# A ring of six single accumulator banks in place of three pairs, in a decoder layer on one core

### What is the reference?

```python
# scan, width 512, 16 states
h = a_t[:, :, None] * a_base * h + b_t[:, None, :] * x_t[:, :, None]
y_t = jnp.einsum('bdn,bn->bd', h, c_t)
...
# both attentions: 16 heads of depth 16; the second one is causal
scores = jnp.einsum('bhqd,bhkd->bhqk', q, k) / hd ** 0.5
attn = jax.nn.softmax(scores, axis=-1)
o = jnp.einsum('bhqk,bhkd->bhqd', attn, v)
...
# mixture: 8 experts of width 1024, the two best of each token
mid = jax.nn.gelu(jnp.einsum('bsd,edf->bsef', h2, e_w1) + e_b1, approximate=False)
eo = jnp.einsum('bsef,efd->bsed', mid, e_w2) + e_b2
moe = jnp.einsum('bse,bsed->bsd', w, eo)
return moe + a
```

### What does the change do?

Each of the six banks is now an entry of its own. A product takes one bank, or two neighbours of a pair if it is listed in `PAIRS`, is a score of more than 512 keys, or is the mixture's accumulator. A single product goes first where its bank is free earliest, then to a bank whose neighbour is in use. The exponentials go over one bank, one head at a time (512 to 1024 instructions); maxima cover at most one bank where keys number 512 or fewer (480 to 704 instructions). The plan's steps are cut finer: a step waits for room of its own size right before it fills, and the two attention passes can alternate after each bank. Some small products are laid closer together so that they fit one bank. The plan's figure for `m_decay` goes from 3.2 to 2.7.

```diff
+PAIRS = ("m_in", "m_z", "m_A", "m_rep", "m_zT", "m_U", "m_J", "x_turn", "s_turn", "r_turn", "neg_rows", "e_bias", "back")
...
-        self.idle = [(i, None, 0.0) for i in range(3)]
+        self.idle = {bank: (None, 0.0) for bank in range(6)}
...
-    def room(self):
-
-        return min((free for _, _, free in self.idle), default=0.0)
-
-    def take(self, *key):
-        slot, before, free = min(self.idle, key=lambda at: at[2])
-        self.idle.remove((slot, before, free))
-        self.clock.at["pe"] = max(self.clock.at["pe"], free)
-        use = self.uses[key] = Use(slot, before)
+    def places(self, size):
+
+
+        if size == 1:
+            return [(self.idle[k][1], k ^ 1 in self.idle, k) for k in self.idle]
+        return [(max(self.idle[k][1], self.idle[k + 1][1]), True, k) for k in (0, 2, 4)
+                if k in self.idle and k + 1 in self.idle]
+
+    def room(self, size=1):
+
+        return min((free for free, _, _ in self.places(size)), default=NEVER)
+
+    def take(self, size, *key):
+        now = self.clock.at["pe"]
+        free, _, bank = min(self.places(size), key=lambda at: (max(at[0], now), at[1], at[0]))
+        self.clock.at["pe"] = max(now, free)
+        before = [self.idle.pop(k)[0] for k in range(bank, bank + size)]
+        use = self.uses[key] = Use(bank, size, [u for u in before if u is not None])
         return use
...
-    def through(self, side, *item):
-
+    def through(self, side, *item, after=0.0):
+
+
+        size = 2 if item[0] in PAIRS else 1
+        yield 0.0, lambda: max(after, self.room(size))
         self.add(*item)
-        self.fill(PE_US[item[0]], *item)
+        self.fill(size, PE_US[item[0]], *item)
         return self.evict(side, OUT_US[item[0]], *item)
...
-            per = 4 if keys <= BANK // 2 else 2 if keys <= BANK else 1
+            per = 2 if keys <= BANK // 2 else 1
             for j0 in range(0, HG, per):
                 yield t, j0, per, keys
 
     def first_pass(self, b, s, n):
-        behind = None
-
-        def max_of(at):
-            self.add("max", *at)
-            return self.evict("dve", 0.2 + at[5] * at[6] / 1000, *at)
-
         for t, j0, per, keys in self.groups(s, n):
             at = ("first", b, s, n, t, j0, per, keys)
+            size = 1 if keys <= BANK else 2
+            yield 0.0, lambda: self.room(size)
             self.add(*at)
-            self.fill(per * (keys / 2400 + 0.06 * (s == SELF)), *at)
+            self.fill(size, per * (keys / 2400 + 0.06 * (s == SELF)), *at)
             self.firsts.setdefault((b, s, n), []).append(at)
-            if behind is not None:
-                max_of(behind)
-            behind = at
-            yield per * keys / 500, self.room()
-        max_of(behind)
+            self.add("max", *at)
+            self.evict("dve", 0.15 + per * keys / 1000, *at)
+            yield per * keys / 500, 0.0
...
-        behind, ready = None, 0.0
+        behind, ready, laid = None, 0.0, 0.0
         for i in used:
             a = max(BLOCKS[s][i][0] - q0, 0) if s == SELF else 0
-            for j0 in range(0, HG, 2):
-                self.pt_base[b, s, n, i, j0] = self.pts
-                self.pts += 1
-                at = ("second", b, s, n, i, j0)
+            for j in range(HG):
+                if j % 2 == 0:
+                    self.pt_base[b, s, n, i, j] = self.pts
+                    self.pts += 1
+                yield 0.0, lambda: self.room()
+                at = ("second", b, s, n, i, j)
                 self.add(*at)
-                self.fill(2 * ((QW - a) / 2400 + 0.06), *at)
-                ready = self.evict("act", 0.2 + 2 * (QW - a) / 1250, *at)
+                self.fill(1, (QW - a) / 2400 + 0.06, *at)
+                ready = self.evict("act", 0.18 + (QW - a) / 1250, *at)
+                yield (QW - a) / 500, 0.0
             if behind is not None:
+                yield 0.0, laid
                 self.values_of(b, s, n, *behind)
-            behind = i, a
-            yield 4 * (QW - a) / 500, max(ready - 0.9, self.room())
-        yield 0, ready
+            behind, laid = (i, a), ready
+        yield 0.0, laid
         self.values_of(b, s, n, *behind)
...
-            if use.before is not None:
-                queue.wait_ge(evicted[use.before.side], use.before.evicted)
+            for before in use.before:
+                queue.wait_ge(evicted[before.side], before.evicted)
...
-                nc.scalar.activation(pt[0:ksz, index % 4, :, a:QW],
-                                     pair(use).rearrange("p (j k) -> p j k", j=2)[0:ksz, :, a:QW],
+                nc.scalar.activation(pt[0:ksz, index % 4, j % 2, a:QW], banks(use)[0:ksz, a:QW],
                                      ACT.Exp, scale=SCALE).then_inc(evicted["act"], 1)
```

More of the change, by code:

```diff
@@ L211, in prepare @@
         yield 1.5, done
-        done = self.work("dve", 2.4, "m_fold", b, q, 1)
-        yield 2, self.room()
+        self.work("dve", 2.4, "m_fold", b, q, 1)
+        yield 2, 0.0
     def scan(self, b, q):
[L216 to L220, removed]
+        spread = yield from self.through("dve", "m_rep", b, q)
+        yield 1, 0.0
+        turned = yield from self.through("act", "m_zT", b, q)
+        yield 1, spread
+        yield from self.through("dve", "m_G", b, q)
         yield 3, turned
@@ L223, in scan @@
             weights = self.work("pool", 2.3, "m_W", b, q, p)
-            done = self.through("dve", "m_U", b, q, p)
+            done = yield from self.through("dve", "m_U", b, q, p)
             yield 2.5, done
@@ L228, in scan @@
             done = self.work("dve", 1.75, "m_H", b, q, p)
[L229 to L237, removed]
+            yield 1.5, done
+            done = yield from self.through("act", "m_J", b, q, p)
+            yield 2.5, done
+            yield from self.through("dve", "m_y", b, q, p)
+            done = self.clock.run("dve", 0.7)
+            yield 2, 0.0
+        yield from self.through("dve", "m_out", b, q, after=done)
+        yield 2, 0.0
     def quarters(self, b, first, last):
@@ L337, in split @@
             at = (b, s, which, h, c)
-            done = self.through("act", "split", *at)
+            done = yield from self.through("act", "split", *at)
             yield 3, done
@@ L354, in values @@
         for n in blocks:
-            self.through("act", "values", b, s, n)
-            yield 2, self.room()
+            yield from self.through("act", "values", b, s, n)
+            yield 2, 0.0
             self.store_late()
@@ L365, in join_cross @@
         yield 2, done
-        done = self.through("dve", "x_turn", b, h)
+        done = yield from self.through("dve", "x_turn", b, h)
         yield 2, done
         if h == 0:
-            done = self.through("act", "x_ctx", b)
+            done = yield from self.through("act", "x_ctx", b)
             yield 1, done
@@ L401, in join_self @@
         yield 1.5, turned
-        done = self.through("dve", "s_turn", b, h)
+        done = yield from self.through("dve", "s_turn", b, h)
         yield 3, done
@@ L414, in join_mixture @@
         yield 2, done
-        done = self.through("dve", "r_turn", b, h)
+        done = yield from self.through("dve", "r_turn", b, h)
         yield 2, done
@@ L418, in join_mixture @@
         self.clock.run("dve", 1.4, self.clock.run("act", 1.3, done))
-        yield 2, self.room()
-        done = self.through("dve", "logits", b, h)
+        yield 2, 0.0
+        done = yield from self.through("dve", "logits", b, h)
         yield 2, done
@@ L423, in join_mixture @@
         yield 4, done
-        done = self.through("dve", "w_turn", b, h)
+        done = yield from self.through("dve", "w_turn", b, h)
         self.add("w_store", b, h)
         yield 2, done
-        self.through("dve", "e_bias", b, h)
-        yield 1, self.room()
+        yield from self.through("dve", "e_bias", b, h)
+        yield 1, 0.0
     def after_done(self, b, *needs):
@@ L452, in first_stream @@
             yield 0.0, lambda: self.fetched.get((b, u), NEVER)
-            steps = sum(1 for _ in self.groups(s, n))
+            steps = 2 * sum(1 for _ in self.groups(s, n))
             for i, step in enumerate(self.first_pass(b, s, n)):
@@ L472, in second_stream @@
             need = self.after_done(b, ("rows", u + 1), ("end", u - 1))
-            yield 0.0, lambda: max(need(), self.rows_ready.get((b, s, n), 0.0), self.room())
-            steps = sum(1 for k0, _ in BLOCKS[s] if s == CROSS or k0 < n // G * QW + QW)
+            yield 0.0, lambda: max(need(), self.rows_ready.get((b, s, n), 0.0))
+            steps = (2 * HG + 1) * sum(1 for k0, _ in BLOCKS[s] if s == CROSS or k0 < n // G * QW + QW)
             for i, step in enumerate(self.second_pass(b, s, n)):
@@ L562, in steps @@
                     yield 0, done
-                    self.through("dve", "back", b, m % CH)
+                    yield from self.through("dve", "back", b, m % CH)
     def end_of_attentions(self, b):
```

(72 more changed lines are left out.)

116 lines of the change are left out of this document (58 added, 58 removed).

### What does the profiler show before the change?

The page is one execution under the profiler, slowest core; times in us unless marked ns, Lnnn a source line. Parts: engine busy times, 40 slices in busy tenths (PEclk is TensorE's granted clock), DMA queues, the critical chain, the costliest instruction groups (busy, mean ns, idle before and its releaser), DMA issues.

```text
span 3883.6 us, 48831 instructions
## 1 busy us (share of the span) xinstructions
PE 3429.3 (88%) x19713; PEld 2424.1 (62%) x19713; DVE 2114.3 (54%) x3890; ACT 1332.9 (34%) x1854; POOL 741.4 (19%) x601
## 2 busy tenths in 40 slices
PE   4678878899997888889999789889999978789998
PEld 3555554478876555457888555446888744437887
DVE  4555455556765455555666455655566444544554
ACT  1123433443322433343332243334333243343332
POOL 0021110012222130002322203001223213002331
PEclk9778987999998899899999899999999989898999
DMA  2011111011112121001111212010111122111211
GB/s 64 0 34 43 50 29 36 13 44 49 55 43 83 43 58 33 24 24 42 55 54 53 72 35 62 25 36 29 51 55 54 56 62 66 34 28 52 63 60 44
DMA packets 126083, 175.79 MB, mean 45 GB/s; under 512 B 19908, under 2 KB 88662, under 8 KB 125846
## 3 DMA queue, kind: packets, MB, share of 16 engines
q1 hardware_dynamic: 125858, 172.67, 15.3%
HBM read 148.47 MB, written 24.15 MB: 44 GB/s over the span
## 4 chain that ended last, share of the span: by engine, by line
PE 67%; DVE 11%; issue 3%; ACT 2%; SPq 1%; DMA 1%; POOL 0%; DVEq 0%; ACTq 0%; POOLq 0%
PE PS L1272 18%; PE PS L1286 18%; PE PS L930 6%; DVE mx L1776 5%; PE PS L1192 5%; PE PS L1171 4%; PE PS L1139 2%; PE PS L1220 2%; PE PS L1208 1%; PE PS L1050 1%; PE PS L1012 1%; PE PS L1036 1%; PE PS L1154 1%; PE PS L1200 1%; ACT pt L1406 1%
## 5 line engine op out<-in xcount | busy, mean ns | idle before, releaser
L1286 PE MATMUL PS<-mid,w 128*128 128x512 f32 x3072 | 780.0, 390 | 0.0
L1437 ACT ACTIVATE mid_in<-PS,eb 128x512 f32<-128x512 f32 x512 | 353.2, 690 | 983.6 <-PE PS L1272 983.5
L1286 PEld LDWEIGHTS PS<-mid,w 128*128 128x128 f32 x3072 | 578.4, 188 | 121.5
L1406 ACT ACTIVATE pt<-PS 128x1024 f32<-128x1024 f32 (+4 forms) x512 | 421.2, 861 | 458.8 <-PE PS L1174 233.3
L1776 DVE TENSOR_REDUCE mx<-PS 128x4 f32<-128x616 f32 (+5 forms) x480 | 448.0, 960 | 182.9 <-PE PS L1143 134.2
L1919 DVE CAST mid<-mid_in 128x512 fp32r<-128x512 f32 x512 | 228.0, 445 | 573.4 <-ACT mid_in L1437 572.7
L1921 DVE TENSOR_TENSOR mid<-mid_in,mid 128x512 fp32r<-128x512 f32 x512 | 378.9, 740 | 17.6
L2037 POOL TENSOR_TENSOR w<-w_in,w 128x512 fp32r<-128x512 f32 x128 | 214.7, 1679 | 825.3 <-ACT w L1429 825.3
L1171 PE MATMUL PS<-qs,keys 99*128 99x512 bf16 (+4 forms) x1024 | 287.2, 368 | 94.3 <-DVE mx L1776 52.5
L1139 PE MATMUL PS<-keys,qs 96*128 96x154 bf16 (+4 forms) x1280 | 264.1, 321 | 111.6 <-issue 62.0
L1139 PEld LDWEIGHTS PS<-keys,qs 96*128 96x128 bf16 x1280 | 108.5, 107 | 253.6 <-issue 96.0
(11 more groups left out here) (243 smaller groups left out, 5142.3 us busy)
## 6 DMA issues: line engine op xcount, KB each, us to landing
w_in<-in_L_ffn_e_w SPq DMA_DIRECT2D x128, 256.0 KB, 2.8
w1a_in<-in_L_ffn_e_w SPq DMA_DIRECT2D x64, 256.0 KB, 3.0
w1b_in<-in_L_ffn_e_w SPq DMA_DIRECT2D x64, 256.0 KB, 3.1
keys<-k_store SPq DMA_DIRECT2D x48, 192.0 KB, 3.2
raw<-w_store SPq DMA_DIRECT2D x32, 256.0 KB, 3.5
oT<-w_store SPq DMA_DIRECT2D x32, 256.0 KB, 3.4
xq_store<-parts SPq DMA_DIRECT2D x16, 384.0 KB, 3.4
qs<-xq_store SPq DMA_DIRECT2D x32, 192.0 KB, 3.4
```

The source lines that it names most:

```text
L1286: m = nc.tensor.matmul(pair(use)[:, k * BANK:(k + 1) * BANK], w2[:, f, a, k * P:(k + 1) * P], mid[:, n % (LAG + 1), bb, :], start=(f == 0 ...
L1406: nc.scalar.activation(pt[0:ksz, index % 4, :, a:QW], pair(use).rearrange("p (j k) -> p j k", j=2)[0:ksz, :, a:QW], ACT.Exp, scale=SCALE). ...
L1437: nc.scalar.activation(mid_in[:, n % (LAG + 1), BANK:], PS[:, 6 + n % 2, :], ACT.Gelu, bias=eb1[:, e, f:f + 1]).then_inc(gelu_made, 1)
```

### How fast was the old version?

| | |
|---|---|
| median of three runs | 3885.39 us (3883.27 to 3889.07) |
| the profiled execution's own time | 3884.88 us |
| its span | 3883.6 us |
| TensorE (PE) busy | 3429.3 us, 88% of the span |
| VectorE (DVE) busy | 2114.3 us, 54% |
| ScalarE (ACT) busy | 1332.9 us, 34% |
| GpSimd (POOL) busy | 741.4 us, 19% |
| mean granted TensorE clock | 0.918 |

### Faster or slower?

The edit saved 3.8% of the run time.

The kernel after takes 3738.06 us (median of four runs, 3736.10 to 3742.57) beside 3884.99 us for the kernel before: a ratio of 0.962, with a 95% interval of 0.9597 to 0.9644. That is 147 us less, where 80 us were predicted.

A forecast was written before the change was run, and what follows sets the result against it. TensorE was taken to set the pace in the attentions and woven scan, so the gain had to come from its gaps: 67 (waits) + 21 (clock) - 8 (instructions) = 80 us off 3885, or 3805 us, range 3725 to 3888.

The forecast's parts named there:

- single banks are held for a shorter time: Attentions and scan: evicting 512 maxima takes 685 ns against 1220 for a pair; up to six products in flight.
- the sum: Whole kernel: 67 us of waits plus 21 of clock minus 8 of instruction cost, 80 us off 3885.
- TensorE's three largest waits for maxima and exponentials: Attentions and woven scan: 52.5 + 22.2 + 21.0 = 95.7 us waiting for accumulators to be emptied, the main term.
- the 0.7: Share of the 95.7 us of waits taken as recovered, 67 us, since finer pieces still wait for one another.
- it interleaves worse: Part of the slower case: the finer order of work interleaves worse; slower was given a chance of 0.14.
- Its strongest rival: Waits are latency of a VectorE chain, not lack of slots; with added costs 3948 us; slower had chance 0.14.
- The extra cost of more instructions: VectorE: 224 more maxima at about 0.15 us, 34 us; ScalarE: 512 more exponentials at about 0.17 us, 87 us.
- The part on TensorE's path: A quarter of the maxima's 34 us, 8 us, and none of the exponentials' 87 us, as both engines have slack.
- The clock's part: Four attention stages: fewer gaps raise TensorE's clock above 0.88; 2% of about 513 busy us each is 41, half counted, 21 us.

### Why was the prediction right about the direction and wrong about the cause?

The forecast of a faster kernel held: 3738 us against 3805, inside the range of 3725 to 3888 us. The reason given for it, that single banks are held for a shorter time, is not what made the kernel faster. The direction came out right by luck: the gain came from the new order of the work, to which the sum gave no term.

**The main cause is the order of the work.** With the plan's finer steps alone, on three pairs and with maxima and exponentials as wide as before, the kernel took 3738.4 us, as much as with the whole change (3738.1). The largest piece is one line: a maximum is listed right after the product that it reads and not after the next first-pass product. That alone took the kernel before to 3774.7 us, 110 us less, where the whole change gave 147. Its profile has 56 us less in TensorE's gaps, 34 of them waits for maxima, and 48 us less busy time, with the granted clock at 0.926 rather than 0.918. The second pass cut per product gave 53 us alone, room asked for right before each fill outside the attention passes 47 us, and one figure of the plan, 2.7 in place of 3.2 us for an operation of the scan, 19 us. They add up to 229 us, but the finer steps together took 156 us off the 3894.8 us that the kernel before took beside them. So the pieces are not independent; which waits they share is not shown.

**How a late maximum costs time.** VectorE does its list in order. In the kernel before, a maximum is listed only after the next first-pass product; whatever VectorE work of the scan the plan places before that stands ahead of the maximum, while the product's pair stays in use. VectorE and then TensorE (first pass, L1139) of the kernel before (start us, us, line, operation):

```profile
1515.70 1.55 DVE L1776 TENSOR_REDUCE mx<-PS 128x1 f32<-128x640 f32 x2
1517.16 0.94 DVE L1621 RECIPROCAL ends<-ends 128x128 f32<-128x128 f32 x1
1518.02 0.90 DVE L1622 RECIPROCAL ends<-F 128x128 f32<-128x128 f32 x1
...
1519.83 0.81 DVE L1776 TENSOR_REDUCE mx<-PS 128x1 f32<-128x640 f32 x1
1520.56 2.34 DVE L1684 TENSOR_TENSOR_SCAN V<-W,V 128x1056 f32<-128x1056 f32 x1
...
1523.04 0.82 DVE L1776 TENSOR_REDUCE mx<-PS 128x1 f32<-128x640 f32 x1
```

```profile
1514.97 0.43 PE L1139 MATMUL PS<-keys,qs 96*128 96x512 bf16 x2 [0.39 <-DVE mx L1776]
...
1515.30 0.43 PE L1139 MATMUL PS<-keys,qs 96*128 96x512 bf16 x2
...
1515.63 0.44 PE L1139 MATMUL PS<-keys,qs 96*128 96x512 bf16 x2
...
1518.36 0.45 PE L1139 MATMUL PS<-keys,qs 96*128 96x512 bf16 x2 [0.45 <-ACT qs L1394]
...
1523.92 0.82 PE L1139 MATMUL PS<-keys,qs 96*128 96x512 bf16 x2 [0.54 <-DVE mx L1776]
```

The third product was made at 1515.63; its maximum began at 1519.83, after the scan's reciprocals. The fourth was made at 1518.36, and its maximum waited for the scan until 1523.04. TensorE then stood idle for 0.54 us until that maximum was done, and went on at 1523.92. With the maximum listed at once, the three products that answer to the first three above, and their maxima, read (TensorE, then VectorE):

```profile
1454.38 0.44 PE L1136 MATMUL PS<-keys,qs 96*128 96x512 bf16 x2
...
1454.71 0.43 PE L1136 MATMUL PS<-keys,qs 96*128 96x512 bf16 x2
...
1455.05 0.43 PE L1136 MATMUL PS<-keys,qs 96*128 96x512 bf16 x2
```

```profile
1455.92 2.28 DVE L1773 TENSOR_REDUCE mx<-PS 128x1 f32<-128x640 f32 x3
1458.11 2.35 DVE L1681 TENSOR_TENSOR_SCAN V<-W,V 128x1056 f32<-128x1056 f32 x1
```

Three maxima in a row, and then the scan. If the n-th maximum of the trace is paired with the n-th first-pass product, a maximum began 2.52 us on average after its product's last score matmul in the kernel before, and a pair was held for 4.07 us from the first matmul on, of which the maximum itself is 0.96. With the maximum at once it is 0.90 and 2.44 us, at the same 0.96 us for the maximum. The Trainium skill, "PSUM — Partial Sum Buffer", section "Engine vs sequencer instructions", says that VectorE's queue is strictly first in, first out. This trace agrees: the product of the fourth maximum was done at 1518.87, but the maximum began only at 1523.04, after the scan that was listed ahead of it.

**Step by step.** The prediction read TensorE's three largest waits for maxima and exponentials as lack of banks and took 0.7 of their 95.7 us, 67 us, as recovered by shorter holds; for the 0.7 it named no number. These waits did shrink, by 40 us, to 55.3 us, but not through more banks: with the finer steps on three pairs they came to 51.6 us. The hold was long because the maximum came late, not because it was wide. What failed is the step from "TensorE waits for a maximum" to "the maximum takes too long". A look at when VectorE began the maximum would have told the two apart. The prediction named the new order only as a risk, that it interleaves worse. Its strongest rival, that the waits are latency of a chain through VectorE, was near the mark for the maxima, but was given as a reason for a slower kernel.

For the maxima the shorter hold itself hardly came. Among those that the change narrowed (512 keys or fewer), paired as above, a maximum took 0.52 us with the whole change instead of 0.90 us with maxima over pairs, of twice the scores, and the rest of the change in place. But it began 1.47 us after its product instead of 0.97, so a hold lasted 2.37 us instead of 2.43. For the exponentials it did come: paired in the same way, a hold fell from 1.71 us with both wide to 1.21 us with only the maxima wide, and TensorE's waits for exponentials from 63.8 to 28.3 us.

The extra cost of more instructions was sized well as a sum of durations: 34 and 87 us were forecast for VectorE and ScalarE, 33 and 91 us measured. The engines' busy time with them, in which overlaps count once, grew by 14 and 48 us only. The part on TensorE's path was put at 8 us for the maxima and none for the exponentials. With maxima kept over pairs and the rest of the change in place the kernel took 3665.7 us, 72 us less than with the whole change, and the first pass shows where: 38 us less idle time before its products and 30 us less busy time in them. Single-bank exponentials gained about as much: 3739.0 us with both wide, 3665.7 us with only the maxima wide. So the two narrowings cancel, and the net worth of the ring is about nothing: 3738.1 us with it, 3738.4 us on three pairs. The Trainium skill, "Perfetto Trace Analysis", section "Optimizing Scalar/DVE Operations", says that breaking instructions up may let work end sooner where ScalarE and VectorE are not saturated but cause gaps on another engine; here the exponentials agree (73 us) and the maxima do not (72 us the other way), though VectorE is busy only 56% of the span.

The clock's part was sized at 21 us; busy time fell by 55 us, with the granted clock up from 0.918 to 0.932. The 21 us rest on four stages of 513 busy us; that figure is of a stretch of 600 us, longer than the stage in it. The four stages have 1776 busy us, and by the same working give 18 us. Nor did fewer gaps go with a higher clock everywhere: in the last stage the gaps fell from 70 to 53 us and the clock from 0.89 to 0.86.

**What stays open.** Each of these kernels has an order of its own, since the plan is made anew, and one figure of the plan alone moves the time by 0.6% (19 us by the medians). How much of the 72 us is VectorE's extra work and how much the order around the maxima is not separated; with maxima over pairs VectorE is busy with them for only 14 us less. The 73 us of the exponentials, too, are of two kernels with different orders. Nor is the ring worthless for a given order: the order of the kernel after, done on three pairs, took 4012.8 us.

### What carries over to other kernels?

Where an engine waits for an accumulator, look first at when its eviction began, and what the evicting engine did between the product's end and that start; only if it began at once is the eviction's width the matter. In a static order, try an eviction listed right after its product, ahead of other work on its engine (here 110 us), and room asked for at the moment of the fill. When a change alters both resources and order, run the new order on the old resources before crediting either.
